# Exponents in the pairs' banks, earlier scores, a third staging place for w_out, and a weight group ahead of the down weights

## The edit

Four things change. In the scan, the exponent tiles 3 and 5 go to the two banks of the first pair (`pair[0]`) and tile 6 to the first bank of the second; 0, 1, 2, 4 and 7 stay in `PS`. The first half of the scores follows gate unit 13 instead of 14 and is read out by VectorE before the chain on the decays. `w_out` is staged in three places; the first weighing of x by GpSimd, whose tile overlaps the third place, follows eleven scaled tiles. In the FFN, group 4 is loaded ahead of the first FFN's down weights (group 5 stays behind them), and the loads of the input parts 1, 2 and 3 wait until pieces 0, 2 and 3 of the first weight group have landed.

```diff
     wst = [cv("s_ws0", rs + 20480, [128, DM], F32),
-           cv("s_ws1", OFF["R_E"] + 16 * CW * 2, [128, DM], F32)]
+           cv("s_ws1", OFF["R_E"] + 16 * CW * 2, [128, DM], F32),
+           cv("s_ws2", rs + 12288, [128, DM], F32)]
+    WSB = [0, 2, 1, 0, 2, 1, 0, 2, 1, 0, 2, 1, 0, 1, 0, 1]
...
     def wout_load(e, f):
-        if f >= 2:
-            e.wait_ge(s_wo, f - 1)
-        e.dma_start(wst[f % 2][:, :], w_out[ts(f), :]).then_inc(s_wl[f % 2], 16)
+        b = WSB[f]
+        if b in WSB[:f]:
+            e.wait_ge(s_wo, f - WSB[:f][::-1].index(b))
+        e.dma_start(wst[b][:, :], w_out[ts(f), :]).then_inc(s_wl[b], 16)
...
             e.wait_ge(p_wt, 1)
             wout_load(e, 0)
+            wout_load(e, 1)
             e.wait_ge(p_g, 2)
             e.wait_ge(p_b, 2)
-            for f in range(1, 4):
+            for f in range(2, 13):
                 wout_load(e, f)
             e.wait_ge(p_pd, 2)
+            e.wait_ge(s_wo, 11)
             for a in range(2):
                 x_weigh(e, 0, a)
-            for f in range(4, 16):
+            for f in range(13, 16):
                 wout_load(e, f)
...
-                    if v in (14, 16):
-                        q = (v - 14) // 2
+                    if v in (13, 16):
+                        q = (v - 13) // 3
...
             e.tensor_copy(T3[:, 0:TQ], La[:, :]).then_inc(p_v, 1)
+            e.wait_ge(b_si, n_sil[(1, 17)])
+            e.memset(Ll[96:99, :], 1.0).then_inc(p_one, 1)
+            e.tensor_tensor(bass.AP(diagD, 0, [[DIN, 128], [128, 16], [1, 128]]),
...
+            e.wait_ge(a_tr, 48)
+
+            def scores_out(q):
+                e.wait_ge(p_b, q + 1)
+                e.tensor_copy(B_tok[:, ts(q, 1024)], PT[:, :]).then_inc(p_bv, 1)
+                e.tensor_copy(G[:, ts(q, 1024)], P1[:, :]).then_inc(p_gv, 1)
+
+            scores_out(0)
             e.wait_ge(p_a, 1)
...
             e.tensor_copy(L3[:, 2 * TQ:3 * TQ], Db[:, :]).then_inc(p_v, 1)
-            e.wait_ge(b_si, n_sil[(1, 17)])
-            e.memset(Ll[96:99, :], 1.0).then_inc(p_one, 1)
...
+            scores_out(1)
...
-                if v == 14:
+                if v == 12:
                     e.wait_ge(p_v, 5)
                     e.activation(Db[:, :], Db[:, :], AF.Ln).then_inc(p_a, 1)
                     e.activation(gs[:, :], bass.AP(La, Q - 1, [[TQ, 128], [Q, 4]]),
                                  AF.Exp).then_inc(p_a, 1)
+                if v == 14:
                     e.wait_ge(p_v, 9)
...
+        XK = [PS[:, :], PS[:, :], PS[:, :], pair[0][:, 0:512], PS[:, :], pair[0][:, 512:1024],
+              pair[1][:, 0:512], PS[:, :]]
...
                         e.wait_ge(s_y, 2 * NCH)
+                        e.wait_ge(f_w0[0], 32)
                         ffn_x(e, xf_dram, 1, f_x2[1])
                         e.wait_ge(s_sq, NCH)
-                        ffn_x(e, xf_dram, 2, f_x2[2])
...
-                    if c > 1 or j:
+                    if j in (3, 6):
+                        e.wait_ge(s_hh, 2 * (c - 1) + (1 if j == 3 else 2))
+                    elif j in (4, 7):
+                        e.wait_ge(s_ex, 8 * c + j - 1 - (j == 7))
+                    elif j in (1, 2) or (j == 0 and c > 1):
                         e.wait_ge(s_ex, 8 * c + j)
-                    exponents(e, c, j, PS[:, :])
+                    exponents(e, c, j, XK[j])
...
                     e.wait_ge(s_hb, 2 * c + a + 1)
+                    if c:
+                        e.wait_ge(s_ex, 8 * c + 6 + a)
...
-                            e.activation(E[j // 2][:, ts(j % 2, 512)], PS[:, :],
+                            e.activation(E[j // 2][:, ts(j % 2, 512)], XK[j],
                                          AF.Exp).then_inc(s_ex, 1)
...
                 group(0, g, g % 2, 0, w_g2, w_u2, INTER2)
+            e.wait_ge(f_u, 16 * 3)
+            group(0, 4, 0, 0, w_g2, w_u2, INTER2)
...
-            for g in (4, 5):
-                e.wait_ge(f_u, 16 * (g - 1))
-                group(0, g, g % 2, 0, w_g2, w_u2, INTER2)
+            e.wait_ge(f_u, 16 * 4)
+            group(0, 5, 1, 0, w_g2, w_u2, INTER2)
...
-            ffn_x(e, xf_dram, 3, f_x2[3])
+            for j in (2, 3):
+                e.wait_ge(f_w0[j], 32)
+                ffn_x(e, xf_dram, j, f_x2[j])
```

More of the change, by code:

```diff
@@ L236, in build @@
     p_b, p_bv, p_gd = sem("p_b"), sem("p_bv"), sem("p_gd")
-    p_sel, p_dD, s_wl, s_wo = sem("p_sel"), sem("p_dD"), [sem("s_wl0"), sem("s_wl1")], sem("s_wo")
+    p_sel, p_dD, s_wl, s_wo = sem("p_sel"), sem("p_dD"), [sem(f"s_wl{b}") for b in range(3)], sem("s_wo")
     p_rl, s_rl, s_hb = sem("p_rl"), [sem("s_rl0"), sem("s_rl1")], sem("s_hb")
@@ L780, in _ @@
             e.tensor_copy(T3[:, 0:TQ], La[:, :]).then_inc(p_v, 1)
+            e.wait_ge(b_si, n_sil[(1, 17)])
+            e.memset(Ll[96:99, :], 1.0).then_inc(p_one, 1)
+            e.tensor_tensor(bass.AP(diagD, 0, [[DIN, 128], [128, 16], [1, 128]]),
+                            bass.AP(c_ident, 0, [[128, 128], [0, 16], [1, 128]]),
+                            bass.AP(c_dcol, 0, [[16, 128], [1, 16], [0, 128]]),
+                            ALU.mult).then_inc(p_dD, 1)
+            e.wait_ge(a_tr, 48)
[4 more added lines that the diff above has]
+            scores_out(0)
             e.wait_ge(p_a, 1)
@@ L830, in _ @@
             for f in range(16):
-                e.wait_ge(s_wl[f % 2], 16 * (f // 2 + 1))
+                e.wait_ge(s_wl[WSB[f]], 16 * (WSB[:f].count(WSB[f]) + 1))
                 e.wait_ge(b_mm, UN[(1, "z", f, 1)] + 1)
-                e.tensor_scalar(wout[:, ts(f, DM)], wst[f % 2][:, :], c_ssmcol[:, f:f + 1], None,
+                e.tensor_scalar(wout[:, ts(f, DM)], wst[WSB[f]][:, :], c_ssmcol[:, f:f + 1], None,
                                 ALU.mult).then_inc(s_wo, 1)
```

## The program it belongs to

```python
xn = layernorm(x)
# branch 1: a Mamba-2 block and a gated FFN (1024 -> 2752 -> 1024)
h = rmsnorm(xn) * norm_w
z, xBC, dt = split(h @ in_proj_w.T, [2048, 2048 + 2048 + 256], axis=-1)
xBC = silu(depthwise_conv4(xBC) + conv_b)          # x (32 heads x 64), B, C (128 each)
dt = softplus(dt + dt_bias);  dA = exp(dt * A)
# for each token t:  H = H * dA_t + dt_t * B_t x_t ;  y_t = H C_t ;  y += D * x
y = rmsnorm(y * silu(z)) * ssm_norm_w
h1 = xn + y @ out_proj_w.T
a = h1 + (silu(n(h1) @ gate_w.T) * (n(h1) @ up_w.T)) @ down_w.T   # n = rmsnorm
# branch 2: a gated FFN on xn, int32 weights / 127 (1024 -> 3072 -> 1024)
f = (silu(xn @ wg.T) * (xn @ wu.T)) @ wd.T
out = x + a + f
```

## Where the time went without the edit

| what | before |
|---|---|
| time, median of 3 runs (lowest to highest) | 1935.49 us (1932.22 to 2133.85) |
| the profiled execution: time; span of its slowest core, core 0 | 1939.11 us; 1937.6 us |
| spans of the 8 cores | 1918.8 to 1937.6 us |
| TensorE busy (share of the span) | 1723.5 us (89%) |
| VectorE, ScalarE, GpSimd busy | 846.0, 614.4, 389.4 us |
| mean granted TensorE clock of core 0 | 0.965 |

### One profiled run, no edit

The page is one execution under the profiler, slowest core; times in us unless marked ns, Lnnn a source line. Parts: engine busy times, 40 slices in busy tenths (PEclk is TensorE's granted clock), DMA queues, the critical chain, the costliest instruction groups (busy, mean ns, idle before and its releaser), DMA issues.

```text
span 1937.6 us, 25457 instructions; the slowest of 8 cores (1918.8 to 1937.6 us)
## 1 busy us (share of the span) xinstructions
PE 1723.5 (89%) x9522; PEld 825.3 (43%) x9522; DVE 846.0 (44%) x980; ACT 614.4 (32%) x819; POOL 389.4 (20%) x254
## 2 busy tenths in 40 slices
PE   1579897999897888888899983999999999999999
PEld 1235554444443444444344441444444444444443
DVE  4389866799526888884133330221111211111111
ACT  2234774666354565563133320110000111111000
POOL 3540672240124343341000010000000000001221
PEclk9789998999897999999999996999999999999999
DMA  7823230212462222216735229018226621112444
GB/s 159 152 65 99 92 115 33 40 27 71 130 212 87 89 78 78 89 67 153 136 56 121 105 59 149 14 31 228 98 98 124 104 44 16 29 17 74 163 163 141
DMA packets 91986, 184.57 MB, mean 95 GB/s; under 512 B 19566, under 2 KB 49518, under 8 KB 90650
## 3 DMA queue, kind: packets, MB, share of 16 engines
q1 hardware_dynamic: 39210, 126.19, 19.4%
q0 software_dynamic: 50784, 56.49, 18.3%
q10 hardware_dynamic: 1872, 0.27, 0.1%
HBM read 185.21 MB, written 42.73 MB: 118 GB/s over the span
## 4 chain that ended last, share of the span: by engine, by line
PE 58%; DMA 4%; ACT 4%; issue 2%; DVE 1%; POOL 0%; ACTq 0%; DVEq 0%; POOLq 0%; SPq 0%
PE P L1550 32%; PE P L1572 17%; DMA F_w<-w_u 4%; PE P L1167 3%; ACT s_E L1337 1%; PE PS L254 1%; ACT s_x L1366 1%; PE PS L256 1%; DVE s_xn L1266 1%; PE P L1135 1%; ACT s_Hb L1345 1%; PE P L1141 1%; PE PT L1109 1%; PE P L1144 1%; ACT s_xn L1326 1%
## 5 line engine op out<-in xcount | busy, mean ns | idle before, releaser
L1550 PE MATMUL P<-F_x,F_w 128*128 128x512 bf16 (+1 forms) x2944 | 644.6, 382 | 50.9 <-DMA F_w<-w_u 48.1
L1550 PEld LDWEIGHTS P<-F_x,F_w 128*128 128x128 bf16 (+1 forms) x2944 | 288.1, 98 | 400.2 <-issue 62.5
L1643 DVE TENSOR_TENSOR F_h<-F_h,P 128x512 bf16<-128x512 bf16 (+1 forms) x184 | 126.5, 688 | 543.4 <-PE P L1550 511.1
L1604 ACT ACTIVATE F_h<-P 128x512 bf16<-128x512 f32 (+1 forms) x184 | 109.7, 596 | 701.3 <-PE P L1550 701.2
L1572 PE MATMUL P<-F_wd,F_h 128*128 128x512 bf16 x1024 | 226.4, 380 | 0.0
L1653 DVE SCALAR_TENSOR_TENSOR F_io<-P,F_io 128x1024 f32<-128x1024 f32 x32 | 39.2, 1225 | 282.9 <-PE P L1572 282.9
L1572 PEld LDWEIGHTS P<-F_wd,F_h 128*128 128x128 bf16 x1024 | 98.8, 98 | 124.0 <-issue 6.8
L1167 PE MATMUL P<-wout,s_ynT 128*128 128x512 bf16 x512 | 128.8, 382 | 8.5 <-DVE s_xn L1266 8.5
L667 DVE SCALAR_TENSOR_TENSOR acc<-xbc,c_convw,acc 128x1024 bf16<-128x1024 bf16 x108 | 130.6, 1279 | 0.0
L262 DVE TENSOR_TENSOR s_E<-s_E,s_G 128x512 bf16<-128x512 bf16 x128 | 113.3, 904 | 30.6 <-ACT s_E L1337 28.7
L1425 POOL DMA_DIRECT2D F_w<-w_g x11 | 9.7, 878 | 552.3 <-PE P L1550 381.0
(11 more groups left out here) (201 smaller groups left out, 1768.1 us busy)
## 6 DMA issues: line engine op xcount, KB each, us to landing
stg<-x_own SPq DMA_DIRECT2D x32, 512.0 KB, 3.8
F_w<-w_g POOLq DMA_DIRECT2D x10, 1024.0 KB, 12.2
F_w<-w_u POOLq DMA_DIRECT2D x10, 1024.0 KB, 17.5
stg<-x_pre SPq DMA_DIRECT2D x16, 512.0 KB, 5.9
Wx<-w_in POOLq DMA_DIRECT2D x8, 1024.0 KB, 12.3
sz_dram<-zst SPq DMA_DIRECT2D x32, 256.0 KB, 2.5
s_ws<-w_out POOLq DMA_DIRECT2D x16, 512.0 KB, 5.1
s_sz<-sz_dram SPq DMA_DIRECT2D x16, 512.0 KB, 3.3
```

Source lines behind the costliest of these rows:

```text
L1550: mm = e.matmul(pr[0:kw, ts(j, 512)], w[:, o:o + kw], xs, start=(dc == 0), stop=(dc == NDC - 1))
L1604: e.activation(Hh[0:kw, o:o + 512], pairs[u % 3][0:kw, 0:512], AF.Silu, scale=SCL if n == 0 else 1.0).then_inc(f_si, 1)
L1643: e.tensor_tensor(Hh[0:kw, o:o + 512], Hh[0:kw, o:o + 512], pairs[u % 3][0:kw, 512:1024], ALU.mult).then_inc(f_rel, 1)
```

## Expected

The prediction took TensorE (89% busy) to bound the kernel, so its waits on the path count. Gains of 12 + 6 + 41 + 7 = 66 us gave 1869 us, with 1848 to 1888 as the range.

## Timing with the edit

Change in run time: -2.5%.

The change makes the kernel faster: 0.9753 of the time before, with a 95% interval of 0.9724 to 0.9781. The kernel after ran in 1884.13 and 1886.64 us, the kernel before in 1931.98 to 1935.49 us. Two more runs of the kernel after, at 1928.35 and 2090.88 us, and one of before, at 2133.85 us, fell into a slower state (in the two of the kernel after, cores 4 to 7 were granted 0.87 to 0.95 of the clock); such runs are left out of every ratio and time given here. The profiled execution spans 1885.1 us on its slowest core, core 5, and 1876.9 to 1885.1 us over the eight cores.

A forecast was written before the change was run, and what follows sets the result against it.

The forecast's parts named there:

- four gains: TensorE waits to go: 12 us at the scores, 6 before the scan, 41 at FFN group 4, 7 at the FFN's start.
- The main cause of the outcome: First FFN: loading group 4 one group earlier removes the 39.75 us wait and 1.5 us of half clock, 41 us.
- The counter-case: FFN: down weights and group 5 load slower beside a running TensorE, the 40 us wait moves to group 5; about 1930 us.
- The start of the FFN: First FFN weights no longer share the queues with 3 MB of inputs, which now follow; 7 us, an estimate.
- the FFN's two terms: In the first FFN: 41 us from loading group 4 earlier and 7 us from inputs that follow the first weights.
- The scores: End of the scores: TensorE's wait for their read-out behind VectorE's decay chain goes, 9.3 us plus some 3 of clock, 12.
- The scan's start: Before the scan: about 6 of the 9.9 us wait for the last scaled w_out tile goes; gate values stored last remain.
- The scan: Scan chunks: next to nothing from the 36.1 us of exponent-bank waits; TensorE would wait in one place instead of three.

## Review

### Why the prediction was right in its range, and where it was off

The forecast was 1869 us, with 1848 to 1888 as the range; the time was 1884 to 1887 us, inside the range by 1 to 4 us and 15 to 18 us above the likeliest case. Of four gains that were to sum to 66 us, three came near their size, one was too large, and a cost of 11.6 us was not in the sum. All stages are given as medians over the eight cores.

**The main cause of the outcome was forecast and is shown.** Before, TensorE stood for 39.75 us in the first FFN, because the weights of group 4 were queued behind the down weights. GpSimd, which asks for both in the order of its program, stood for 110.11 us at the down weights, until 1152.45, since these had to wait for the second FFN's norm to be stored; so group 4 was asked for at 1154.18, though its buffer had been read at about 1098, with the end of group 2. The forecast was 41 us for loading them a group earlier. With this part alone on the kernel before, the time fell to 0.9783 and the first FFN up to its down projection from 390.3 to 350.0 us: 40.3 us, 39.1 of them behind the first group of units. In the whole change the part behind the first group fell by 37.2 us, from 324.7 to 287.5. The counter-case, that the wait would move to group 5, did not come: in the kernel after, 544 matmuls run through all of groups 4 and 5 without a break. Not foreseen was a new wait of 3.25 us on the slowest core, core 5: the rows for the second FFN's norm, asked for 9 us behind group 4's weights, took until about 1107 to land.

**The start of the FFN** was put at 7 us, for 3 MB of inputs that no longer compete with the first weights. The first group of units took 65.0 us before, 64.9 with group 4's part alone and 55.3 in the whole change: 9.7 us. In the trace before, on core 0, TensorE was granted 0.78 of its clock there (915 to 938) and waited 7.65 and 0.73 us for weights; after, on core 5, the first 368 matmuls run from 910.90 without such a wait. The order of the input loads was not tried alone, but it is the only other edit in the FFN. So the 48 us forecast for the FFN's two terms, where 47.4 were measured, came out so near by luck: one was about 4 us too large, the other 3 too small.

**The scores** were put at 12 us, 9.3 us of wait and 3 of clock. The stretch of the 32 gate units, which holds them, fell from 129.9 to 118.0 us, 11.9. On core 0 before, it held the wait of 9.3 us and a granted clock of 0.96; on core 5 after, no wait and 1.00. No run tried this part alone.

**The scan's start** was put at 6 of the 9.9 us that TensorE stood before it; the median rest fell by 1.8 us (10.1 to 8.3). Even this is hardly clear of chance: where the order was that of before, with group 4's part alone, the rest was 8.8 us, and in the two runs that kept the new order with another scan it was 6.8 and 7.9. The forecast took the gate values stored last for what would remain. The trace shows another rest. On core 5 the weighing of x on GpSimd, which the change puts behind eleven scaled tiles, runs from 553.91 to 557.85; VectorE's scores beside it take 4.52 us for three, so the tiles of `w_out` are held up too, and the last three loads follow late, one staging place after another:

```profile
553.91 3.94 POOL L277 TENSOR_TENSOR s_xw<-s_x,s_pd 128x1024 bf16<-128x1024 bf16 x2 [2.45 <-DVE wout L842]
...
559.36 1.19 POOL L249 DMA_DIRECT2D s_ws<-w_out  x2 [1.51 <-DVE wout L842]
...
565.20 0.75 DVE L842 TENSOR_SCALAR wout<-s_ws,c_ssmcol 128x1024 bf16<-128x1024 f32 x1 [5.74 <-DMA s_ws<-w_out]
...
566.51 0.90 POOL L249 DMA_DIRECT2D s_ws<-w_out  x1 [5.96 <-DVE wout L842]
...
570.71 0.75 DVE L842 TENSOR_SCALAR wout<-s_ws,c_ssmcol 128x1024 bf16<-128x1024 f32 x1 [3.42 <-DMA s_ws<-w_out]
```

The gate units of core 5 end at 560.5, the last tile is scaled at 571.46, the scan starts at 572.01. That the order of weighing and loads is the reason is read from these rows and was not tried in a run.

**The scan is the step that failed.** The forecast said of the exponents in three banks that they bring next to nothing, because the chunk hangs on VectorE's scores, which end with GpSimd's decay of the state, "so TensorE will wait in one place instead of three". This much was right. In the kernel after, on core 5, the decay runs from 734.66 to 738.66 in one chunk, the scores beside it take 3.84 us, the tail starts at 738.87, and a chunk at full clock lasts 20.31 us, as before. The Trainium skill's page "SBUF — State Buffer", section "Who interferes with whom", states that a VectorE instruction with two inputs in SBUF contends with a GpSimd instruction that reads SBUF; the trace agrees, since one score that has GpSimd at rest takes 0.42 us, and the two beside the decay 3.84.

What was wrong is the price of one long wait, taken as zero. Before, TensorE rested in four pieces a chunk, of 0.23, 1.10, 0.89 and 0.55 us, at full clock in every steady chunk. After, one piece of 2.57 us stands ahead of the output projection, with 0.46 us elsewhere, and behind it the granted clock is at half in many chunks: eight matmuls took 3.43 us there instead of 1.89, and such a chunk up to 22.92 us instead of 20.31. The scan grew from 324.6 to 336.2 us. With the exponents put back into one bank and all else kept, it took 324.6 us again and the kernel 1876 to 1879 us, 0.9683 of before; with the three banks kept and eight useless matmuls put into the rest, it took 322.9 us and the kernel 1873 to 1875 us, 0.9665. The intervals of both, up to 0.9706 and 0.9688, lie below that of the change, 0.9724 to 0.9781. The Trainium skill's page "TensorE: Matmul & The Clock Gate", section "What's actually happening", says that TensorE's clock is passed at 1.2 or at 2.4 GHz by how busy the engine has been; the trace agrees as to the two levels, with the eight matmuls granted 0.50 behind some of these rests and 1.00 behind others. Why five of thirteen such rests on core 5 left the clock at full and eight did not is open. Open is also what counts, the length of one piece, the sum in a chunk (2.77 us before, 3.03 after) or its place: the added matmuls shorten both the piece and the sum.

The sum as measured, with 47.4 us for the FFN's two terms: 11.9 + 1.8 + 47.4 - 11.6 = 49.5 us, where 66 were forecast; 11.6 of the missing 16.5 are the scan's clock and 4.2 the scan's start.

### What to carry to other kernels

Before a wait is removed, ask what its engine will wait for next, and for how long in one piece: here 2.77 us of rest a chunk cost no clock in pieces of at most 1.10 us, and 3.03 us with 2.57 of it in one piece cost 11.6 us over the scan, because TensorE's clock fell behind it. If the chain runs through other engines, either leave the rest in pieces or fill it with work, as the two runs did that gave the 11.6 us back. The large gain was an order of loads: where one engine asks for them in turn, a load that has to wait for another stage (here the down weights, behind the norm) holds up the load behind it (here group 4), though that one's buffer is free and its data is needed first.

### What the runs showed of the hardware that had not been expected

A rest of TensorE of 2.57 us in a chunk of 20.31 us was enough to bring the granted clock to half behind it (0.54 over the next 3.44 us), though not every time; rests of 0.23 to 1.10 us, 2.77 us in every chunk, left it at 1.00. Eight idle-filling 128x512 matmuls per chunk, 1.89 us in the profile, made the kernel faster instead of slower: the scan took 322.9 us with them and 336.2 without, the kernel 1873 to 1875 us and 1884 to 1887.
